# Expert stage of a vision tower on one core: threshold tables moved between the first experts' products, weights' buffers refilled by halves, fewer mark transfers, second bias added by VectorE

## Chip, cores, metric

One core of a Trainium2 chip. The metric is the device time of one execution in microseconds; the median of three runs before the change is 1846.15.

## What is computed

64 images of 3x224x224 go through a shifted patch embedding, one attention layer and a mixture of experts. The part that the change touches is the last one. Each of the 12608 tokens (64 x 197, 192 wide) goes to the expert of its largest probability; an expert takes the 1970 tokens of highest probability, all others keep their own row:

```
probs = softmax(xf @ switch_w + switch_b); prob_max = max(probs); routes = argmax(probs)
rank  = place of a token among those of its expert, by falling prob_max (ties by number)
keep  = rank < capacity                      # capacity = 1970
h = gelu(buf[e] @ w1[e] + b1[e])             # 192 -> 768
o = h @ w2[e] + b2[e]                        # 768 -> 192
out = where(keep, o, xf) * prob_max          # added to the residual
```

## The kernel before

It is written engine by engine in Bass: each engine has its own instruction list in a block, and semaphores order them. Nothing is scheduled by a tool; the order in the code is the order on the engine.

**Images** (lines 237 to 1336): a software pipeline over 64 images. Its last step writes each token's record (192 values, mean, rstd, probability, number) into DRAM, grouped by expert.

**Search** (L1618 to L1759 on VectorE, L1529 to L1584 on TensorE). For each expert the capacity's threshold probability is wanted. `pe_e` holds all probabilities, 16 rows of 788 per expert. VectorE counts those above a candidate (`count`, L1663), TensorE adds the counts over an expert's 16 rows (`total`, L1542), 23 times (STEPS). Before that, small operations make the row tables: where each of the 57 tiles (PAIRS) of 256 records begins, and which expert it has (L1685 to L1696, plan step "vals"). After the last step come: the count above the threshold (L1731), the mask of ties (L1733) and its running sum (L1735), how many ties may stay (`room`, `lim`), the number of the last kept token (`cutc`), and the table of threshold and last number per tile (`tct`, L1759), which GpSimd reads for its marks.

**Weights** meanwhile. SP loads each expert's w1 and w2 in float32 into two buffers (`weights(e)`, L1364), ScalarE copies the high halves to float16 (L1493 to L1495), GpSimd subtracts the low halves (`lows(e)`, L1414 to L1423). Between the second and third expert ScalarE writes pad records ("marks" of the end of each expert's list, L1485 to L1488) and copies the second bias to float16 (L1490); GpSimd makes its low half (L1429).

**Tiles** (`run_tiles`, L1344: eight steps written out, then a loop of eight per pass, then the rest). Step s works on several tiles at once:
- VectorE: final sums of tile s-4 (L1776: output product times kept probability plus `base`), normed rows of tile s (`normed`, L1640), low halves of the hidden layer of tile s-2 in thirds (`low`, L1766), low half of the normed rows (`remainder`, L1648), and `base` of tile s-3 (L1791).
- ScalarE: Gelu and high half in thirds of tile s-2 (`gelu` L1502, `high` L1507), between the first and second the copy of the normed rows of tile s (L1515, L1516), between the second and third the copy of the transposed rows of tile s-1 (L1523).
- TensorE: transposes of tile s-1 (`turned`, L1575), 30 products of 256 columns for the hidden layer of tile s-2 (L1597), and for the output of tile s-3 twice one product with the bias (L1609) and 18 others (L1613), all of 192 columns.
- GpSimd: nine small operations that mark tile s-3's kept tokens (L1444 to L1459), then two scattered writes of the output (L1465). SP loads the records of tile s (L1395).

TensorE waits for all high and low halves (L1581, L1582) before the first tile's product.

## Time and profile before

| | |
|---|---|
| runs | 1843.81, 1846.15, 1847.18 us |
| profiled execution | 1848.7 us, its span 1846.9 |
| busy in the span | PE 89%, DVE 78%, ACT 69%, POOL 72% |
| mean TensorE clock granted | 0.954 of full |
| images / search / tiles | to about 1349 / 1349 to 1437 / from 1437 us |

Busy shares say how much of a stretch an engine works, not who is waited for; the rows below the diff are read for that. PE is TensorE, DVE VectorE, ACT ScalarE, POOL GpSimd. A timeline row gives the start, how long the group took, the instructions (x2: two of them, from the first's start to the last's end), and in brackets the idle time before it and who ended it. The end of a VectorE or ScalarE row overlaps the start of the next, which is read first.

### The profile page before, as it was taken

What the parts mean: (1) busy time and instruction counts of PE and PEld (TensorE: products, weight loads), DVE (VectorE), ACT (ScalarE), POOL (GpSimd) and SP (SyncE); (2) the same over time, 40 slices, a digit from 0 to 9 for tenths busy, and PEclk for the clock granted to TensorE, in tenths of its full rate; (3) what the DMA queues carried; (4) which work ended last, traced back from release to release, by engine and by line L of the source; (5) the groups of instructions that cost most, each with busy time, mean ns of one, the idle gap of its engine ahead of it and who ended that gap; (6) DMA issues with size and microseconds to landing.
All of it is one profiled execution on the core that took longest, in us unless ns stands there. A gap on an engine that the chain in (4) does not pass through costs nothing. (4 is left out here: it accounts for less than half of the span.)

```text
span 1846.9 us, 64746 instructions
## 1 busy us (share of the span) xinstructions
PE 1646.8 (89%) x19512; PEld 1275.2 (69%) x19513; DVE 1446.5 (78%) x4036; ACT 1275.2 (69%) x2413; POOL 1328.1 (72%) x2410
## 2 busy tenths in 40 slices
PE   6789999999999999999999999998732999999998
PEld 5566766766667667667676676676422899999997
DVE  5578888888888888888888888888468566666665
ACT  2477777777777777777777777776422767677774
POOL 6557777777777787777777877775267467777776
PEclk9799999999999999999999999999755899999999
DMA  7122222222222222222222222221055121111110
GB/s 167 42 59 71 54 69 62 55 74 55 61 71 53 66 66 53 73 58 58 73 53 63 69 53 72 59 53 31 11 167 154 30 61 53 53 53 50 55 54 20
DMA packets 132649, 117.90 MB, mean 64 GB/s; under 512 B 11887, under 2 KB 126318, under 8 KB 132586
## 3 DMA queue, kind: packets, MB, share of 16 engines
q1 hardware_dynamic: 118665, 95.89, 21.1%
q0 software_dynamic: 11616, 19.61, 3.2%
q10 hardware_dynamic: 2304, 1.61, 0.3%
q8 instruction: 34, 0.56, 0.1%
q14 instruction: 30, 0.24, 0.0%
HBM read 86.01 MB, written 35.52 MB: 66 GB/s over the span
## 5 line engine op out<-in xcount | busy, mean ns | idle before, releaser
L1128 DVE TENSOR_REDUCE mx<-ps 128x4 f32<-128x788 f32 x384 | 374.6, 976 | 33.3 <-PE ps L873 20.0
L582 ACT ACTIVATE pt<-ps 128x788 f32<-128x788 f32 x384 | 318.4, 829 | 85.9 <-PE ps L793 85.5
L765 PE MATMUL ps<-wfs,xs 121*128 121x193 f16 x3072 | 307.3, 251 | 5.9 <-DVE xs L1022 3.3
L765 PEld LDWEIGHTS ps<-wfs,xs 121*128 121x128 f16 x3072 | 253.7, 99 | 37.1 <-issue 32.6
L1766 DVE TENSOR_TENSOR hl<-hf,hh 128x512 f16<-128x512 f32 x171 | 120.6, 705 | 138.8 <-ACT hh L1507 138.8
L1597 PE MATMUL ps<-xt,w1s 128*128 128x256 f16 x1710 | 198.4, 274 | 2.0 <-issue 1.9
L1465 POOL DMA_INDIRECT out_dram<-orow,xr x114 | 127.6, 1119 | 95.7 <-DVE orow L1776 66.8
L739 PE MATMUL ps<-wst,t 128*128 128x384 f16 (+1 forms) x1280 | 192.2, 289 | 3.7 <-DVE rb L1135 3.4
L808 PE MATMUL ps<-pt,va 128*32 128x197 f32 (+1 forms) x3072 | 170.2, 339 | 19.9 <-ACT pt L582 19.9
L793 PE MATMUL ps<-q2t,kms 64*128 64x197 f16 x1536 | 133.5, 250 | 57.3 <-ACT pt L582 54.2
L1613 PE MATMUL ps<-w2s,hh 128*128 x1368 | 181.1, 247 | 0.0
L1597 PEld LDWEIGHTS ps<-xt,w1s 128*128 x1710 | 164.7, 98 | 23.7 <-issue 3.6
L1502 ACT ACTIVATE hf<-ps 128x512 f32<-128x512 f32 x171 | 100.5, 588 | 108.3 <-PE ps L1597 108.3
L1613 PE MATMUL ps<-w2s,hl 128*128 x684 | 168.3, 246 | 0.0
L746 PE MATMUL ps<-idh,qks 128*128 128x128 f16 (+1 forms) x2304 | 165.5, 210 | 2.5 <-DVE hx L1108 1.4
L468 POOL DMA_INDIRECT records<-rec,idx x128 | 133.5, 1043 | 35.5 <-issue 32.3
L746 PEld LDWEIGHTS ps<-idh,qks 128*128 128x128 f16 (+1 forms) x2304 | 121.3, 98 | 48.9 <-issue 28.6
L793 PEld LDWEIGHTS ps<-q2t,kms 64*128 64x128 f16 x1536 | 48.3, 94 | 135.6 <-issue 77.2
L439 POOL TENSOR_TENSOR qks<-qk,qks 128x192 f16<-128x192 f32 x256 | 135.7, 550 | 7.9 <-ACT qks L612 7.9
L873 PE MATMUL ps<-kms,qt 64*128 64x197 f16 x1536 | 132.8, 251 | 6.6 <-DVE mx L1128 5.2
L1613 PEld LDWEIGHTS ps<-w2s,hh 128*128 128x128 f16 x1368 | 126.1, 97 | 9.8
L612 ACT ACTIVATE qks<-qk 128x384 f16<-128x384 f32 x128 | 66.4, 519 | 94.5 <-DVE qk L1145 94.5
(259 smaller groups left out, 4132.0 us busy)
## 6 DMA issues: line engine op xcount, KB each, us to landing
xb<-in_xt_dram SPq DMA_DIRECT2D x63, 741.1 KB
xr<-records SPq DMA_DIRECT2D x57, 196.0 KB, 2.4
hp<-hx SPq DMA_DIRECT2D x64, 96.0 KB
hr<-hp SPq DMA_DIRECT2D x64, 96.0 KB
f<-in_L_ffn_w_dram SPq DMA_DIRECT2D x8, 576.0 KB, 6.2
hp<-hx SPq DMA_DIRECT2D x64, 51.0 KB
hr<-hp SPq DMA_DIRECT2D x64, 51.0 KB
f<-in_L_ffn_w_dram SPq DMA_DIRECT2D x8, 384.0 KB, 3.7
```

The costliest lines, as they stand in the source:

```text
L439: pool.tensor_tensor(qks[:, 1 - p, t, HEADS * w:HEADS * (w + 1), 1 + w, :], src[:, w, :, :], hi[:, w, :, :], ALU.subtract).then_inc(S["qk_ ...
L468: pool.indirect_dma_start(records, bass.IndirectOffsetOnAxis(ap=idx[:, p, t:t + 1], axis=0), rec[:, p, t, :], None, bounds_check=EXPERTS * ...
L582: act.activation(pt[:, :, 2 * u:2 * u + 2, :].rearrange("p k c n -> p c k n"), ps[:, 2:4, 0:2 * TOK].rearrange("p c (k n) -> p c k n", k=2 ...
L739: last = pe.matmul(o, t1[:, q, a, t * P:(t + 1) * P], wst[:, w, c:c + n], start=(i == 0), stop=(i == 4))
L746: last = pe.transpose(half[:, i, t * P:t * P + n], qks[0:n, q, t, h:h + 2, :, :].rearrange("p h s r -> p (h s r)"), idh[0:n, 0:n])
L765: last = pe.matmul(ps[:, 6, t * 256:t * 256 + D + 1], xs[:, a, k, t * P:(t + 1) * P], wfs[:, w, k, :], start=(k == 0 and j == 0), stop=(k ...
L793: last = pe.matmul(ps[:, 2 + i, kt * TOK:(kt + 1) * TOK], kms[r, 1 - p, u, kt * P:(kt + 1) * P], q2t[r, u, 0:TOK], start=True, stop=True)
L808: last = pe.matmul(ps[32 * i:32 * i + 32, 5, 0:TOK], va[0:n, 1 - p, kt, 4 * g + i, :], pt[0:n, kt, 4 * g + i, :], start=(kt == 0), stop=(k ...
L873: last = pe.matmul(ps[:, i, q * TOK:(q + 1) * TOK], qt[r, u, q * P:(q + 1) * P], kms[r, p, u, 0:TOK], start=True, stop=True)
L1128: dve.tensor_reduce(mx[:, :, 2 * u:2 * u + 2].rearrange("p q i -> p i q"), ps[:, 0:2, 0:2 * TOK].rearrange("p i (q n) -> p i q n", q=2), A ...
L1597: last = pe.matmul(ps[:, 1 + 3 * p + f // 2, (f % 2) * PT:(f % 2 + 1) * PT], w1s[:, bass.ds(e, 1), w * FF + f * P:w * FF + (f + 1) * P], x ...
L1613: last = pe.matmul(y, a[:, 1 - p, at:at + P], w2s[:, bass.ds(e, 1), (2 * f + w) * D:(2 * f + w + 1) * D], start=False, stop=(f == FT - 1 a ...
```

## The change

- `room`, `lim` and the count of ties move on VectorE from behind the running sum into step 2 of the tiles, behind the last `low` of tile 0 (`cut_limit`); `cutc` and the table move into step 3, behind the last `low` of tile 1 (`cut_table`). The matching sums on TensorE move behind the hidden layer of tile 0 and the output of tile 0.
- `normed` and `remainder` of tiles 0 and 1 move up among the mask and the running sum.
- `weights(e)` asks for w1 when two of the three parts of expert e-2 are done, for w2 when all are. The weights of experts 6 and 7 are asked for behind the records of the first four tiles.
- GpSimd starts its low halves after "vals", without the second bias.
- Each expert's pad marks go out in one transfer of 256 rows, not two of 128.
- The second bias stays in float32, broadcast to all partitions (`fb2`), and VectorE adds it to `base`: per tile a register load of the expert's number and two fused multiply-adds. The two bias products per tile go from TensorE.
- TensorE loads the next tile's expert number in the middle of the hidden layer. ScalarE applies a Gelu to one column before the tiles.

```diff
 def weights(e):
     q = e % 2
-    wait(sp, S["f_hi"], 3 * (e - 1))
-    wait(sp, S["f_lo"], 3 * (e - 1))
+    wait(sp, S["f_hi"], 3 * (e - 2) + 2)
+    wait(sp, S["f_lo"], 3 * (e - 2) + 2)
     sp.dma_start(f1[:, q, 0, :], w1[e, 0:P, :]).then_inc(S[f"f_in{q}"], 16)
...
+    wait(sp, S["f_hi"], 3 * (e - 1))
+    wait(sp, S["f_lo"], 3 * (e - 1))
     sp.dma_start(f2[:, q, :, :], w2[e].rearrange("(f p) d -> p f d", p=P)).then_inc(S[f"f_in{q}"], 16)
...
-            for e in range(2, EXPERTS):
+            for e in range(2, EXPERTS - 2):
                 weights(e)
...
                     wait(sp, S[f"y_out{r}"], 32 * q)
+                    if isinstance(s, int) and s == 4:
+                        weights(EXPERTS - 2)
+                        weights(EXPERTS - 1)
+                        sp.dma_start(fb2[:, :, :].rearrange("p e d -> p (e d)"), b2.rearrange("e d -> (e d)").partition_broadcast(P)).then_inc(S["b2_in"], 16)
                     sp.dma_start(xr[:, r, :, :], records[bass.ds(row, PT), :].rearrange("(t p) c -> p t c", p=P)).then_inc(S[f"x4_in{r}"], 16)
...
-            pool.memset(fb2[:, :, :], 0.0).then_inc(S["f_zero"], 1)
...
-            for e in range(3):
-                lows(e)
-            pool.wait_ge(S["b2_hi"], 1)
...
-            for e in range(3, EXPERTS):
+            pool.wait_ge(S["plan"], PLAN["vals"])
+            for e in range(EXPERTS):
                 lows(e)
...
-                        for t in range(2):
-                            act.dma_start(records[bass.ds(end + t * P, P), :], padrec[:, :]).then_inc(S["tail_out"], 16)
-                    act.wait_ge(S["b2_in"], 32)
-                    act.activation(b2s[:, :, :], fb2[:, :, :], ACT.Copy).then_inc(S["b2_hi"], 1)
+                        act.dma_start(records[bass.ds(end, PT), :].rearrange("(t p) c -> p t c", p=P), padtwo).then_inc(S["tail_out"], 16)
...
+            act.activation(warm[:, :], onef[:, 0:1], ACT.Gelu)
...
-                    e = expert["last"] = load(s - 2)
+                    e = expert["last"] = expert["next"] if r != 0 and "next" in expert else load(s - 2)
...
+                        if f == FT // 2 and r != 7 and within(s, 1):
+                            expert["next"] = load(s - 1)
+                if isinstance(s, int) and s == 2:
+                    pe.wait_ge(S["plan"], PLAN["tied"])
+                    total(upto_cut[:, 1:2], c3[:, K_BEFORE:K_BEFORE + P], tied[:, CHUNK - 1:CHUNK], "sums")
+                if isinstance(s, int) and s == 3:
+                    pe.wait_ge(S["plan"], PLAN["lim"])
...
-                        pe.matmul(y, oneh[:, :], b2s[:, bass.ds(e, 1), :], start=True, stop=False)
...
+                if isinstance(s, int) and s == 3:
+                    pe.wait_ge(S["plan"], PLAN["cut_cnt"])
+                    total(upto_cut[:, 2:3], block_sum, cols["cutc"][:, :], "sums")
+                    pe.wait_ge(S["plan"], PLAN["vals_all"])
+                    total(late[:, 0:2 * PAIRS], onef[:, :], vals[:, 2:4, :].rearrange("p a n -> p (a n)"), "sums")
...
                 if within(s, 2):
                     low(2)
+                if isinstance(s, int) and s == 2:
+                    cut_limit()
+                if isinstance(s, int) and s == 3:
+                    cut_table()
...
                     for t in range(2):
                         dve.scalar_tensor_tensor(out=base[:, (r + 1) % 4, t, :], in0=xn4[:, (r + 1) % 4, t, :], scalar=keepp[:, (r + 1) % 4, 1, t:t + 1], in1=x[:, t, 0:D],
                                                  op0=ALU.mult, op1=ALU.add).then_inc(S["based"], 1)
+                    e = dve.value_load(expt[0:1, bass.ds(s - 3, 1)], min_val=0, max_val=EXPERTS - 1)
+                    for t in range(2):
+                        dve.wait_ge(S["based"], 4 * (s - 3) + 1 + t)
+                        dve.scalar_tensor_tensor(out=base[:, (r + 1) % 4, t, :], in0=fb2[:, bass.ds(e, 1), :].rearrange("p e d -> p (e d)"),
+                                                 scalar=keepp[:, (r + 1) % 4, 0, t:t + 1], in1=base[:, (r + 1) % 4, t, :],
+                                                 op0=ALU.mult, op1=ALU.add).then_inc(S["based"], 1)
```

The order of VectorE from the last count to the tiles, before (`xn` are the normed rows, `st` their halves in float16, `hl` the hidden layer's low half):

```order
L1663 TENSOR_SCALAR scr,cnt<-pe_e,lo 128x788
L1733 TENSOR_SCALAR scr<-pe_e,lo 128x788
L1735 SCALAR_TENSOR_TENSOR tied<-onef,scr 128x788
L1640 TENSOR_SCALAR xn<-xr 128x192 x2
L1739 TENSOR_SCALAR room<-ps 128x1
L1742 TENSOR_TENSOR lim<-room,ps 128x1
L1663 TENSOR_SCALAR scr,cutc<-tied,lim 128x788
L1648 TENSOR_TENSOR st<-xn,st 128x2x192
L1640 TENSOR_SCALAR xn<-xr 128x192 x2
L1749 TENSOR_SCALAR prob<-lo,c 128x1
L1751 TENSOR_SCALAR vals<-sel,prob 128x57
L1754 COPY cutc<-ps 128x1
```

and with the change (the last four rows belong to step 2 of the tiles):

```order
L1666 TENSOR_SCALAR scr,cnt<-pe_e,lo 128x788
L1643 TENSOR_SCALAR xn<-xr 128x192 x2
L1738 TENSOR_SCALAR scr<-pe_e,lo 128x788
L1651 TENSOR_TENSOR st<-xn,st 128x2x192
L1643 TENSOR_SCALAR xn<-xr 128x192 x2
L1742 SCALAR_TENSOR_TENSOR tied<-onef,scr 128x788
L1651 TENSOR_TENSOR st<-xn,st 128x2x192
L1643 TENSOR_SCALAR xn<-xr 128x192 x2
L1775 TENSOR_TENSOR hl<-hf,hh 128x512 x2
L1651 TENSOR_TENSOR st<-xn,st 128x2x192
L1775 TENSOR_TENSOR hl<-hf,hh 128x512
```

The limit's chain (`room`, `lim`, the count over `tied`) has left the stretch; the copies to `xn` and `st` of tiles 0 and 1 stand around the mask and the running sum.

VectorE in one tile of the loop, from the last third's subtraction of one step to the first `low` of the next, before:

```order
L1766 TENSOR_TENSOR hl<-hf,hh 128x512
L1791 SCALAR_TENSOR_TENSOR base<-xn,keepp,xr 128x192 x2
L1776 SCALAR_TENSOR_TENSOR orow<-ps,keepp,base 128x192 x2
L1640 TENSOR_SCALAR xn<-xr 128x192 x2
L1766 TENSOR_TENSOR hl<-hf,hh 128x512 x2
L1648 TENSOR_TENSOR st<-xn,st 128x2x192
```

and with the change (`fb` is fb2, the rows of ISA are register work):

```order
L1775 TENSOR_TENSOR hl<-hf,hh 128x512
L1804 SCALAR_TENSOR_TENSOR base<-xn,keepp,xr 128x192 x2
L1806 TENSOR_LOAD expt
L1806 ISA x2
L1809 ISA
L1809 SCALAR_TENSOR_TENSOR base<-fb,keepp,base 128x192 x2
L1785 SCALAR_TENSOR_TENSOR orow<-ps,keepp,base 128x192 x2
L1643 TENSOR_SCALAR xn<-xr 128x192 x2
```

Between the sums `base` and the final sums `orow` stand the register load and two more sums; nothing else has moved there.

## Rows read from the trace of the kernel before

**Rows 1.** Windows: busy us of PE, PEld, DVE, ACT, POOL, clock, DMA share, GB/s.
```profile
1374.00:1424.00 50.00, 13.47 (x46) 11.51 (x46) 40.26 (x164) 17.14 (x19) 31.72 (x18) 0.50 0.65 191
1500.00:1600.00 100.00, 99.30 (x1088) 90.48 (x1086) 65.63 (x145) 69.74 (x126) 72.84 (x159) 1.00 0.19 56
```

**Rows 2.** Timeline, VectorE and ScalarE, one tile: start us, us, engine, line, output<-input.
```profile
1605.17 0.69 DVE L1766 TENSOR_TENSOR hl<-hf,hh 128x512 f16<-128x512 f32 x1 [0.90 <-ACT hh L1507]
1605.78 0.74 DVE L1791 SCALAR_TENSOR_TENSOR base<-xn,keepp,xr 128x192 f32<-128x192 f32 x2
1606.56 0.74 DVE L1776 SCALAR_TENSOR_TENSOR orow<-ps,keepp,base 128x192 f32<-128x192 f32 x2
1607.22 0.66 DVE L1640 TENSOR_SCALAR xn<-xr 128x192 f32<-128x192 f32 x2
1608.08 0.51 ACT L1515 ACTIVATE st<-xn 128x384 f16<-128x384 f32 x1
1612.03 0.73 DVE L1766 TENSOR_TENSOR hl<-hf,hh 128x512 f16<-128x512 f32 x1 [0.86 <-ACT hh L1507]
```

**Rows 3.** Timeline, VectorE and GpSimd, before the search's first step.
```profile
1362.76 1.63 POOL L1419 TENSOR_TENSOR w1s<-f,w1s 128x768 f16<-128x768 f32 x1 [0.52 <-ACT w2s L1495]
1362.80 1.60 DVE L1685 TENSOR_TENSOR start<-end,ntile 128x1 f32<-128x1 f32 x1
1364.44 1.74 DVE L1687 TENSOR_SCALAR ended<-c,end 128x128 f32<-128x128 f32 x1
1366.22 2.46 DVE L1691 SCALAR_TENSOR_TENSOR sel<-c,start,ended 128x128 f32<-128x128 f32 x1
1368.72 1.53 DVE L1694 SCALAR_TENSOR_TENSOR vals<-c,vrow,sel 128x57 f32<-128x57 f32 x1
1370.17 0.24 DVE L1696 TENSOR_SCALAR vals<-sel,c 128x57 f32<-128x57 f32 x1
```

**Rows 4.** Timeline from the last count to the first product.
```profile
1423.90 1.03 DVE L1663 TENSOR_SCALAR_CACHE_REDUCE scr<-pe_e,lo 128x788 f32<-128x788 f32 x1
1425.63 1.84 POOL L1421 TENSOR_TENSOR w1s<-f,w1s 64x768 f16<-64x768 f32 x1
1426.01 3.11 DVE L1735 TENSOR_TENSOR_SCAN tied<-onef,scr 128x788 f32<-128x788 f32 x1
1427.55 3.74 POOL L1423 TENSOR_TENSOR w2s<-f,w2s 128x1152 f16<-128x1152 f32 x1
1435.95 1.01 PE L1575 MATMUL ps<-idh,st 128*128 128x128 f16 x8 [0.22 <-ACT xt L1523]
1436.94 5.44 PE L1597 MATMUL ps<-xt,w1s 128*128 128x256 f16 x30
```

**Rows 5.** The page's DMA issues: KB each, us from issue to landing.
```profile
f<-in_L_ffn_w_dram SPq DMA_DIRECT2D x8, 576.0 KB, 6.2
```

**Rows 6.** Timeline, last thirds of tiles 1, 2 and 54; GpSimd's marks of tile 0.
```profile
1436.24 0.19 POOL L1444 COPY small<-tct 128x2 f32<-128x2 f32 x1 [4.95 <-DVE tct L1759]
1438.51 0.19 POOL L1459 TENSOR_TENSOR keepp<-xr,keepp 128x2 f32<-128x2 f32 x1
1451.05 0.69 DVE L1766 TENSOR_TENSOR hl<-hf,hh 128x512 f16<-128x512 f32 x1 [0.90 <-ACT hh L1507]
1458.10 0.69 DVE L1766 TENSOR_TENSOR hl<-hf,hh 128x512 f16<-128x512 f32 x1 [0.90 <-ACT hh L1507]
1820.90 0.73 DVE L1766 TENSOR_TENSOR hl<-hf,hh 128x512 f16<-128x512 f32 x1 [0.90 <-ACT hh L1507]
```

**Rows 7.** Timeline, TensorE, the bias' product and its follower.
```profile
1608.90 0.25 PE L1609 MATMUL ps<-b2s,oneh 128*128 x1
1608.98 0.39 PE L1613 MATMUL ps<-w2s,hh 128*128 x2
```

**Rows 8.** Source view, marks' register loads (min/median/max ns); timeline, ScalarE beside them.
```profile
L1486 ACTq TENSOR_LOAD <-tails x8: 290/395/632, 1364.7 to 1377.2; - x8
1364.55 0.84 ACT L1493 ACTIVATE w1s<-f 128x768 f16<-128x768 f32 x1 [1.95 <-DMA f<-in_L_ffn_w_dram]
```

More of the change, by code:

```diff
@@ L198, in build @@
         padrec = sb("padrec", [P, REC])
+        padtwo = padrec[:, :].unsqueeze(1).broadcast_to([P, 2, REC])
+        warm = sb("warm", [P, 1])
+        late = ps[:, 7, 2 * D:512]
+        upto_cut = late[:, 2 * PAIRS:2 * PAIRS + 3]
         ended = sb("ended", [P, P])
@@ L1577, in _ @@
             turned(1, 1)
-            pe.wait_ge(S["plan"], PLAN["vals_all"])
-            total(ps[:, 5, 2 * PAIRS:4 * PAIRS], onef[:, :], vals[:, 2:4, :].rearrange("p a n -> p (a n)"), "sums")
             pe.wait_ge(S["plan"], PLAN["rows"])
@@ L1737, in _ @@
-            normed(0, 0, 0, 0)
-            dve.wait_ge(S["sums"], SUMS["g"])
-            dve.tensor_scalar(C["room"], ps[:, 3, 2:3], -1.0, float(CAP), ALU.mult, ALU.add).then_inc(S["plan"], 1)
-            dve.wait_ge(S["sums"], SUMS["before"])
-            dve.wait_ge(S["plan"], PLAN["room"])
-            dve.tensor_tensor(C["lim"], C["room"], ps[:, 4, 8:9], ALU.subtract).then_inc(S["plan"], 1)
-            dve.wait_ge(S["plan"], PLAN["lim"])
-            dve.wait_ge(S["plan"], PLAN["tied"])
@@ L1745, in _ @@
-            dve.wait_ge(S["plan"], PLAN["g_cnt"])
-            count(tied[:, :], C["lim"], ALU.is_lt, "cutc", "plan")
-            remainder(0, 0)
-            normed(1, 1, 1, 0)
-            dve.tensor_scalar(C["prob"], C["lo"], c3[:, K_SCALE:K_SCALE + 1], None, ALU.mult).then_inc(S["plan"], 1)
-            dve.wait_ge(S["plan"], PLAN["lo_prob"])
-            dve.tensor_scalar(vals[:, 2, :], sel[:, 0:PAIRS], C["prob"], None, ALU.mult).then_inc(S["plan"], 1)
-            dve.wait_ge(S["sums"], SUMS["cut"])
@@ L1753, in _, with cut_limit @@
[L1753 to L1759 removed]
+            remainder(1, 1)
+            def cut_limit():
+                dve.wait_ge(S["sums"], SUMS["before"])
+                dve.tensor_scalar(C["room"], upto_cut[:, 0:1], -1.0, float(CAP), ALU.mult, ALU.add).then_inc(S["plan"], 1)
+                dve.wait_ge(S["plan"], PLAN["room"])
+                dve.tensor_tensor(C["lim"], C["room"], upto_cut[:, 1:2], ALU.subtract).then_inc(S["plan"], 1)
+                dve.wait_ge(S["plan"], PLAN["lim"])
+                dve.wait_ge(S["plan"], PLAN["tied"])
+                dve.wait_ge(S["plan"], PLAN["g_cnt"])
+                count(tied[:, :], C["lim"], ALU.is_lt, "cutc", "plan")
+                dve.tensor_scalar(C["prob"], C["lo"], c3[:, K_SCALE:K_SCALE + 1], None, ALU.mult).then_inc(S["plan"], 1)
+                dve.wait_ge(S["plan"], PLAN["lo_prob"])
+                dve.tensor_scalar(vals[:, 2, :], sel[:, 0:PAIRS], C["prob"], None, ALU.mult).then_inc(S["plan"], 1)
@@ new lines, in cut_table @@
+            def cut_table():
+                dve.wait_ge(S["sums"], SUMS["cut"])
+                dve.wait_ge(S["plan"], PLAN["cut_cnt"])
+                dve.tensor_copy(C["cutc"], upto_cut[:, 2:3]).then_inc(S["plan"], 1)
+                dve.wait_ge(S["plan"], PLAN["cut"])
+                dve.tensor_scalar(vals[:, 3, :], sel[:, 0:PAIRS], C["cutc"], None, ALU.mult).then_inc(S["plan"], 1)
+                dve.wait_ge(S["sums"], SUMS["table"])
+                dve.tensor_copy(tct[:, :, :], late[:, 0:2 * PAIRS].rearrange("p (a n) -> p a n", a=2)).then_inc(S["plan"], 1)
+                dve.wait_ge(S["b2_in"], 16)
```

42 lines of the change are left out of this document (14 added, 28 removed).

## The prediction, made before the change was run

> **What bounds the kernel now.** I read the views in this order: the busy shares by stage, then the timeline from the last image to the first expert product, then one tile of the expert stage, engine by engine. The images (to about 1340 us) are untouched by the change. The threshold search behind them is a ping-pong of VectorE and TensorE at clock 0.50, TensorE busy 13.5 of 50 us [rows 1]. In the expert stage TensorE is 99% busy at clock 1.00, while VectorE (66%), ScalarE (70%) and GpSimd (73%) look as if they had room.
>
> That share hides something. In the expert stage VectorE and ScalarE form a closed ring, once per tile [rows 2]: VectorE subtracts the last third of a tile's hidden layer (L1766 at 1605.17), makes the two base sums (L1791, 1605.78), the two final sums (L1776, 1606.56) and the two normed halves of a later tile (L1640, ended 1607.88); only now may ScalarE start on those normed rows (L1515, 1608.08), and behind this copy in its order stand two thirds of the Gelus and the transposed copy, so that VectorE's next last third starts at 1612.03. VectorE's part is 2.71 us (1607.88 - 1605.17), ScalarE's 3.95 (1612.03 - 1608.08): together 6.66 of the 6.86 us between the two subtractions. TensorE sets the pace now, but the ring has only 0.20 us to spare.
>
> **The sum, part by part.** All against the profiled execution (span 1846.9, its time 1848.7, so 1.8 us around the span; the median of the runs is 1846.15, 2.55 lower).
>
> 1. Prelude of the search. GpSimd now waits for the row tables (plan "vals") before it makes low halves. In the trace four VectorE operations stand against GpSimd's subtractions: 1.60, 1.74, 2.46 and 1.53 us; one that falls between two of GpSimd's takes 0.24 for 128x57 [rows 3]. Alone I give the four 0.15 + 0.35 + 0.35 + 0.25 = 1.1 instead of 7.3: **-6.2 us**, all on the path, since the powers, and with them the first step of the search, come behind. Bounds -5.5 and -6.6. The trace agrees with the Trainium skill's page "SBUF — State Buffer", section "Who interferes with whom", by which a VectorE instruction with two SBUF inputs and a GpSimd instruction that reads SBUF shut each other out for a whole instruction.
>
> 2. From the last count to the first product. Now 13.04 us (1423.90 to 1436.94) [rows 4]. After: count 1.05, two normed halves 0.66 [rows 2], tie mask 1.0 (as long as the count over the same 788 columns), remainder 0.55 (384 columns where a last third's 512 take 0.69 [rows 2]), normed 0.66, scan, remainder 0.55, eight transposes at half clock 1.01. The scan's 3.11 us hold a wait for GpSimd's L1421, which ended at 1427.47; it ended itself at 1429.12, so alone it takes 1.65. Sum 7.1, with hand-overs 7.3: -5.7. What leaves this stretch is the chain room, limit, count, marks and table sums. The cover: TensorE waits for all 24 low parts. They start 1.4 us later (1364.2 instead of 1362.76 [rows 3]), but each refill is asked for earlier, and ScalarE issues 8 mark transfers instead of 16. The second weights of an expert land 6.2 us after their issue [rows 5]; with some 2.7 for ScalarE's three copies and 5.8 for GpSimd's three (1.6 + 1.6 + 2.4 and gaps), two buffers give a round of 14.7 for two experts: the last low part ends near 1376 + 3 x 14.7 = 1420. The last count begins at 1417.7, so GpSimd's last operation stands against the normed halves for a while: +0.9. **-4.8 us**, bounds -5.8 and -1 (low parts as late as 1426).
>
> 3. First tiles. The limit (some 1.9 us with its count) now stands on VectorE behind tile 0's last third, and the table behind tile 1's. Counted from the first product, the last thirds of tiles 1 and 2 begin at +14.1 and +21.2 now [rows 6]. Tile 1's slips only to about +14.9, as the ring has no base and final sums yet there. Then: subtraction 0.6, two small operations 0.4, hand-over 0.1, table sum 0.5, copy 0.3, the nine mark operations of GpSimd 2.5 (1436.24 to 1438.70) [rows 6], VectorE's base, bias, final and normed 2.8, ScalarE 3.95: tile 2's last third at +26.1. **+5.0 us**, bounds +3 and +7. ScalarE's table for the Gelu is loaded behind TensorE's first products already: 0.
>
> 4. Every tile, TensorE. Two products of the bias go, 114 in all; one starts 0.08 us before its follower [rows 7]. That is 0.165 us a tile, 9.4 us in all, if TensorE sets the pace. The earlier load of the expert's number closes no gap that I can see: 0.
>
> 5. Every tile, VectorE. Two fused multiply-adds over 128x192 are put between base and final, in the middle of the ring. The like pair, base, is busy for 0.74 and takes 0.78 to the start of the final sums [rows 2]; packed behind each other two take 0.66. I take 0.70; bounds 0.5 and 0.78. The ring becomes 2.71 + 0.70 + 0.04 for a hand-over + 3.95 = **7.40 us**, where TensorE needs 6.80. The ring sets the pace. From tile 2 to tile 54 there are 52 periods, now 362.8 us (1458.10 to 1820.90) [rows 6], 6.98 each with the loop's edges. 52 x (7.40 - 6.98) = **+21.8 us**; bounds +11 (7.2) and +35 (7.65). The saving of point 4 lies inside TensorE's new wait and counts nothing here.
>
> The new pair also needs the expert's number in a register. On ScalarE such a load takes 0.29 to 0.63 us, median 0.395, and its register work 0.15; the first begins at 1364.7, while a copy of 0.84 us begun at 1364.55 runs and two more stand in the queue [rows 8]: a sequencer goes ahead of its engine. VectorE has 1.3 us of queued work at that place, so I take 0; bound +0.55 a tile. The Trainium skill's page "DMA: Bandwidth & Descriptors", section "Latency and other measured facts", puts a floor of about 600 ns on a tensor_load; as an estimate from that page, 52 of them unhidden would make 31 us more.
>
> 6. The last two tiles have no normed rows, TensorE leads again, with 36 products instead of 38 for the output: **-1.0 us**.
>
> The other edits cost nothing: b2's broadcast goes out behind the last weights, long before tile 0's base; SP issues one transfer of marks less; four row loads ahead of the weights of experts 6 and 7 delay these by some 2 us, inside point 2's bounds.
>
> Sum: -6.2 - 4.8 + 5.0 + 21.8 - 1.0 = +14.8. Span 1861.7, profiled execution 1863.5, median 1846.15 + 14.8 = **1861.0 us**: slower.
>
> **The rivals.**
> - TensorE keeps the pace, faster. If the new pair slips into VectorE's idle time outside the ring: -6.2 - 4.8 + 4 (the late tables still reach TensorE) - 9.4 = -16.4, 1829.7. For it speak VectorE's 66%. Against it: the idle time lies ahead of L1766, which waits for ScalarE, and not between 1605.17 and 1607.88. It decides at 0.20 us: the pair must cost the ring less than that. 0.13.
> - Half a ring: 7.2 us, and all gains in full: 11.4 - 6.6 - 5.8 + 4 - 1 = +2, 1848. 0.05.
> - The register load, or GpSimd's small reads, add 0.3 to 0.55 to VectorE's part: +15.6 to +28.6, 1877 to 1890. For it: the pair reads two SBUF inputs, as the operations of [rows 3] do that stood for a whole GpSimd operation. 0.12.
> - GpSimd's low parts finish no earlier than now (1431.29) [rows 4]: the first product waits until about 1432.5 and point 2 gives nothing: +7 more, 1868. For it: the later start. Against it: the earlier refills. 0.05.
> - The forecast itself: 0.65.
>
> **How the numbers follow.** The likeliest case, with its own bounds, lies between 1850 and 1872. The end at 1882 takes in the smaller part of the register case; 1850 leaves out the faster rival and half a ring. Outside is a bit under 0.2. 0.2% (3.7 us) is about what a measurement of this kernel can tell from no change. Faster: 0.13. Same: 0.05. Slower: 0.65 + 0.12 + 0.05 = 0.82.
>
> **What would show it.** Right: the last third's subtraction recurs every 7.3 to 7.5 us; TensorE waits in each tile and its share falls to about 92%; ScalarE's copy of the normed rows starts within 0.1 us of their end, not behind its own first third; the prelude's four operations take about 1.1 us together; the first product comes near 1425.9. Wrong: a period below 7.0 with TensorE still at 99% (the ring is not closed as I read it), or above 7.6 with a gap between base sums and bias sums (the load is not hidden); low parts that end after 1425 (point 2); a wait above 7 us in the first tiles (point 3).

## The result and the profile after

The changed kernel takes 1866.72 us (median of four runs, 1864.73 to 1867.70), the kernel before 1846.66 beside it: a ratio of 1.0103, 95% interval 1.0088 to 1.0118. It is slower by 20.1 us; the forecast was 14.8 slower. The profiled execution took 1867.7 us, its span is 1865.9 (before 1846.9).

The page of the changed kernel: busy time, and the chain of work that ended last.

```profile
PE 1656.1 (89%) x19398; PEld 1253.9 (67%) x19399; DVE 1471.5 (79%) x4151; ACT 1280.1 (69%) x2413; POOL 1317.5 (71%) x2408
...
ACT 9%; DVE 7%; issue 7%; PE 2%; DVEq 2%; ACTq 0%; POOL 0%; POOLq 0%
ACT hf L1501 3%; ACT xt L1522 3%; DVE xn L1643 2%; ACT hh L1506 2%; DVE base L1809 2%; DVEq L1806 1%; ACT st L1515 1%; PE ps L1541 1%; DVE base L1804 1%; DVE orow L1785 1%; PE ps L1589 1%; PE ps L1611 0%; DVE scr L1666 0%; DVE hl L1775 0%; DVE scr L1671 0%
```

The same chain in the kernel before:

```profile
PE 22%; DVE 2%; issue 2%; ACT 0%; POOL 0%; DVEq 0%; POOLq 0%
```

TensorE's share of it falls from 22% of the span to 2%; ScalarE has 9% now and VectorE 7%. The chain follows the ring: Gelu, transposed copy, normed rows, bias sums. It also names VectorE's queue (DVEq), with the register load L1806 for 1% of the span. Whether that load costs time can't be read from this row; the run with the pair twice, below, answers it.

Windows, with the columns of [rows 1]: the prelude and search, and the same 100 us of the expert stage.

```profile
1363.00:1419.00 56.00, 15.51 (x54) 13.09 (x53) 45.29 (x182) 22.52 (x26) 41.69 (x23) 0.50 0.82 237
1500.00:1600.00 100.00, 95.48 (x986) 79.32 (x983) 69.52 (x164) 68.41 (x122) 66.57 (x148) 1.00 0.18 53
```

TensorE falls from 99.3 to 95.5% busy at the same granted clock of 1.00 (the 2.4 GHz level) [rows 1]. It makes 986 products in 100 us where it made 1088. VectorE's share rises by 4 points only. The busy shares alone would not name the bound: no engine but TensorE is above 70%.

One tile of the ring, VectorE and then ScalarE (answers to [rows 2]).

```profile
1617.80 0.73 DVE L1775 TENSOR_TENSOR hl<-hf,hh 128x512 f16<-128x512 f32 x1 [0.90 <-ACT hh L1506]
1618.45 0.74 DVE L1804 SCALAR_TENSOR_TENSOR base<-xn,keepp,xr 128x192 f32<-128x192 f32 x2
1619.11 0.73 DVE L1809 SCALAR_TENSOR_TENSOR base<-fb,keepp,base 128x192 f32<-128x192 f32 x2
1619.88 0.74 DVE L1785 SCALAR_TENSOR_TENSOR orow<-ps,keepp,base 128x192 f32<-128x192 f32 x2
1620.54 0.66 DVE L1643 TENSOR_SCALAR xn<-xr 128x192 f32<-128x192 f32 x2
...
1625.19 0.72 DVE L1775 TENSOR_TENSOR hl<-hf,hh 128x512 f16<-128x512 f32 x1 [0.90 <-ACT hh L1506]
```

```profile
1621.23 0.52 ACT L1514 ACTIVATE st<-xn 128x384 f16<-128x384 f32 x1 [1.09 <-DVE xn L1643]
1621.66 0.29 ACT L1515 ACTIVATE st<-xn 128x128 f16<-128x128 f32 x1
1621.86 0.58 ACT L1501 ACTIVATE hf<-ps 128x512 f32<-128x512 f32 x1
1622.47 0.63 ACT L1506 ACTIVATE hh<-hf 128x512 f16<-128x512 f32 x1
1623.01 1.01 ACT L1522 ACTIVATE xt<-ps 128x1024 f16<-128x1024 f16 x1
1623.91 0.59 ACT L1501 ACTIVATE hf<-ps 128x512 f32<-128x512 f32 x1
1624.53 0.63 ACT L1506 ACTIVATE hh<-hf 128x512 f16<-128x512 f32 x1
```

VectorE works without a gap from 1617.80 to 1621.20, which is 3.40 us (2.71 before). ScalarE now sits idle for 1.09 us ahead of its copy of the normed rows and starts 0.03 us after their end. Its part lasts 3.96 us to the next last third at 1625.19. The period is 7.39.

The prelude (answers to [rows 3]).

```profile
1363.81 0.15 DVE L1688 TENSOR_TENSOR start<-end,ntile 128x1 f32<-128x1 f32 x1
1364.00 0.35 DVE L1690 TENSOR_SCALAR ended<-c,end 128x128 f32<-128x128 f32 x1
...
1364.38 0.35 DVE L1694 SCALAR_TENSOR_TENSOR sel<-c,start,ended 128x128 f32<-128x128 f32 x1
1364.77 0.28 DVE L1697 SCALAR_TENSOR_TENSOR vals<-c,vrow,sel 128x57 f32<-128x57 f32 x1
...
1368.59 1.03 DVE L1666 TENSOR_SCALAR_CACHE_REDUCE scr<-pe_e,cand 128x788 f32<-128x788 f32 x1
```

The four operations take 1.13 us together instead of 7.33. The last row is the first step of the search; before, it began at 1373.79.

From the last count to the first product (answers to [rows 4]).

```profile
1418.78 1.03 DVE L1666 TENSOR_SCALAR_CACHE_REDUCE scr<-pe_e,lo 128x788 f32<-128x788 f32 x1
...
1419.74 2.72 DVE L1643 TENSOR_SCALAR xn<-xr 128x192 f32<-128x192 f32 x2
...
1419.98 2.36 POOL L1428 TENSOR_TENSOR w2s<-f,w2s 128x1152 f16<-128x1152 f32 x1
1422.38 0.62 DVE L1738 TENSOR_SCALAR scr<-pe_e,lo 128x788 f32<-128x788 f32 x1
...
1424.17 1.79 DVE L1742 TENSOR_TENSOR_SCAN tied<-onef,scr 128x788 f32<-128x788 f32 x1
...
1426.78 1.01 PE L1570 MATMUL ps<-idh,st 128*128 128x128 f16 x8 [2.01 <-DVE st L1651]
1427.79 1.46 PE L1589 MATMUL ps<-xt,w1s 128*128 128x256 f16 x6
```

It is 9.01 us instead of 13.04. The first normed pair, 0.66 us when alone, takes 2.72: it ends at 1422.46, just behind GpSimd's last low part (1422.34).

The first tiles (answers to [rows 6]): last third of tile 1, table sum and copy, first mark of tile 0, base and bias sums, last third of tile 2.

```profile
1442.64 0.69 DVE L1775 TENSOR_TENSOR hl<-hf,hh 128x512 f16<-128x512 f32 x1 [0.90 <-ACT hh L1506]
1443.75 0.48 PE L1541 MATMUL ps<-vals,onef 128*128 128x114 f32 x2 [1.51 <-DVE vals L1765]
1444.26 0.28 DVE L1767 COPY tct<-ps 128x114 f32<-128x114 f32 x1 [0.57 <-PE ps L1541]
1444.73 0.18 POOL L1444 COPY small<-tct 128x2 f32<-128x2 f32 x1 [22.39 <-DVE tct L1767]
1447.18 0.74 DVE L1804 SCALAR_TENSOR_TENSOR base<-xn,keepp,xr 128x192 f32<-128x192 f32 x2 [2.64 <-POOL small L1444]
1448.27 0.76 DVE L1809 SCALAR_TENSOR_TENSOR base<-fb,keepp,base 128x192 f32<-128x192 f32 x2 [0.35 <-DVE base L1804]
1454.38 0.72 DVE L1775 TENSOR_TENSOR hl<-hf,hh 128x512 f16<-128x512 f32 x1 [0.90 <-ACT hh L1506]
```

The last row stands 26.59 us behind the first product, 21.16 before. VectorE waits 2.64 us for the marks, which waited for the table.

The last third of tile 54; the register load on VectorE (min/median/max ns); the transfers of an expert's second weights (KB, us to landing).

```profile
1840.56 0.69 DVE L1775 TENSOR_TENSOR hl<-hf,hh 128x512 f16<-128x512 f32 x1 [0.90 <-ACT hh L1506]
```

```profile
L1806 DVEq TENSOR_LOAD <-expt x57: 300/305/551, 1447.2 to 1856.1; - x57
```

```profile
f<-in_L_ffn_w_dram SPq DMA_DIRECT2D x8, 576.0 KB, 6.7
```

From tile 2 to tile 54 it is 386.18 us, 7.43 for each of 52 periods. Most are 7.40; one in eight is 7.48 and one in eight, at the loop's edge, 7.57.

Where the 19.0 us of the two spans lie, by the starts of these rows:

| stretch | before | after | difference | forecast |
|---|---|---|---|---|
| up to the second mask of the scores | 1357.90 | 1359.26 | +1.4 | 0 |
| to the first step of the search | 15.89 | 9.33 | -6.6 | -6.2 |
| to the last count | 50.11 | 50.19 | +0.1 | 0 |
| to the first product | 13.04 | 9.01 | -4.0 | -4.8 |
| to tile 2's last third | 21.16 | 26.59 | +5.4 | +5.0 |
| 52 periods | 362.80 | 386.18 | +23.4 | +21.8 |
| to the end | 26.0 | 25.3 | -0.7 | -1.0 |

The first line is no effect of the change: in the fourteen profiles of this study the second mask begins anywhere between 1356.75 and 1360.50. So profiles are compared from that mask on, and 1 to 2 us of any difference of two single spans mean nothing.

The stretch from the last count to the first product spreads as well. Six profiles (this one and five of the runs below) have the same code there, and it takes 7.01, 7.76, 8.54, 8.54, 8.63 and 9.01 us, of which this profile's is the longest. It follows GpSimd, whose last low part ends 1.3 to 3.6 us behind the start of the last count; from there to the first product it is 5.45 to 5.75 us in all six.

### The profile page after: what moved, and what is told of

Same layout as the page of the kernel before. It is cut to its first block and busy times, and to the rows that moved or that the text cites. A ratio compares the mean times of both kernels' runs of the same rounds, so it can differ in the third digit from the quotient of the medians.

```text
span 1865.9 us, 64973 instructions
## 1 busy us (share of the span) xinstructions
PE 1656.1 (89%) x19398; PEld 1253.9 (67%) x19399; DVE 1471.5 (79%) x4151; ACT 1280.1 (69%) x2413; POOL 1317.5 (71%) x2408
## 5 line engine op out<-in xcount | busy, mean ns | idle before, releaser
L1589 PE MATMUL ps<-xt,w1s 128*128 128x256 f16 x1710 | 206.7, 275 | 12.8 <-issue 12.6
L1589 PEld LDWEIGHTS ps<-xt,w1s 128*128 x1710 | 159.9, 98 | 48.0 <-issue 25.7
```

The costliest lines, as they stand in the source:

```text
L1589: last = pe.matmul(ps[:, 1 + 3 * p + f // 2, (f % 2) * PT:(f % 2 + 1) * PT], w1s[:, bass.ds(e, 1), w * FF + f * P:w * FF + (f + 1) * P], x ...
```

## The experiments

The theory: a closed chain (VectorE's last third, base, bias, final sums and normed rows; then ScalarE's seven operations) sets the pace at 7.40, where TensorE would need 6.80 or less, and the pair of bias sums is what made it longer than TensorE's work. The main rivals: something else of the change slows every tile; VectorE is short of time as such, wherever the pair stands; the register load or the ports shared with GpSimd cost the time. All ratios are to the kernel before, run on the same chip.

### One part undone, one part alone

**The bias by TensorE again** (the changed kernel, with b2's halves made and multiplied as before):

```
+                        pe.matmul(y, oneh[:, :], b2s[:, bass.ds(e, 1), :], start=True, stop=False)
...
-                    e = dve.value_load(expt[0:1, bass.ds(s - 3, 1)], min_val=0, max_val=EXPERTS - 1)
-                    for t in range(2):
-                        dve.wait_ge(S["based"], 4 * (s - 3) + 1 + t)
...
```

> The changed kernel with the second bias back on TensorE, as in the kernel before (b2s made in the prelude, two products a tile, no pair of sums on VectorE); tables, refills and marks stay changed. Theory (the ring of VectorE and ScalarE sets the pace, and the pair is what lengthened it): the ring is back at 6.66 us, TensorE leads again with 6.98 us a tile, 52 x (6.98 - 7.43) = -23 us against the changed kernel: 1843 to 1844 us, 3 us faster than the kernel before, because the earlier first product (-9 us) and the later tables (+5.4) stay. Rival (the later tables or GpSimd's lows slow every tile): a period that stays above 7.2 and 1855 us or more.

Measured: 1848.7 us, ratio 1.0003 (0.9995 to 1.0012). The pair is what slows each tile: the period falls from 7.43 to 7.055. But it was to be 6.98, and the time 5 us less; the period makes 3.9 of that. Its tiles show where: in the loop passes the two around an edge take 7.50 and 7.71, where the kernel before has 7.50 and 6.97. The rest of the change costs something at the edge that the ring had hidden. Tile 2's last third also comes 1.2 us later behind the second mask than in the changed kernel, with the halves of the second bias made again.

**The pair alone**, in the kernel before (with b2's broadcast ahead of it, and without its halves):

```
-                        pe.matmul(y, oneh[:, :], b2s[:, bass.ds(e, 1), :], start=True, stop=False)
...
+                    e = dve.value_load(expt[0:1, bass.ds(s - 3, 1)], min_val=0, max_val=EXPERTS - 1)
+                    for t in range(2):
+                        dve.wait_ge(S["based"], 4 * (s - 3) + 1 + t)
...
```

> The kernel before with nothing but the second bias moved to VectorE (broadcast load, register load, two sums behind the base sums; no products of the bias on TensorE). Theory: period 7.40 to 7.43 instead of 6.98, 52 x 0.42 to 0.45 = +22 to +23 us, the last tiles -0.7: 1867 to 1869 us, about as slow as the whole change. Rival (the pair hides, and something else of the change costs the time): TensorE's 9.4 us come in, 1837 us. Rival (the pair is worse where GpSimd's marks come sooner or later): a period outside 7.3 to 7.5.

Measured: 1865.68 us, ratio 1.0099 (1.0084 to 1.0113), period 7.425 as in the whole change (7.427). It is 1 to 3 us under the expected 1867 to 1869. Less work stands in its prelude (no zeroed b2, no b2 halves): the search begins 11.99 us behind the second mask instead of 15.89, and the first product comes 2.7 us earlier behind that mask. This one part makes nearly the whole loss.

### The pair's length, and its place

**The pair twice.** The second time it writes into a tile that nobody reads.

```
+                    for t in range(2):
+                        dve.scalar_tensor_tensor(out=dup[:, t, :], in0=fb2[:, bass.ds(e, 1), :].rearrange("p e d -> p (e d)"),
+                                                 scalar=keepp[:, (r + 1) % 4, 0, t:t + 1], in1=xn4[:, (r + 1) % 4, t, :],
...
```

> The changed kernel with the pair of sums made twice, the second time into a tile of its own that nobody reads. Theory of the ring: each pair adds its 0.70 us to every period: 8.07 to 8.10 instead of 7.40, 52 x 0.68 = +35 us, 1900 to 1903 us. Rival (the pair's first instance was slow for another reason than its length, such as the register load): a second one adds less than 0.5 a tile, under 1893 us. Rival (ports): more than 0.8 a tile.

VectorE of that run, two last thirds and what lies between them.

```profile
1623.67 0.73 DVE L1776 TENSOR_TENSOR hl<-hf,hh 128x512 f16<-128x512 f32 x1 [0.90 <-ACT hh L1507]
1624.32 0.73 DVE L1805 SCALAR_TENSOR_TENSOR base<-xn,keepp,xr 128x192 f32<-128x192 f32 x2
1624.98 0.73 DVE L1810 SCALAR_TENSOR_TENSOR base<-fb,keepp,base 128x192 f32<-128x192 f32 x2
1625.64 0.73 DVE L1814 SCALAR_TENSOR_TENSOR dup<-fb,keepp,xn 128x192 f32<-128x192 f32 x2
1626.41 0.74 DVE L1786 SCALAR_TENSOR_TENSOR orow<-ps,keepp,base 128x192 f32<-128x192 f32 x2
...
1631.73 0.73 DVE L1776 TENSOR_TENSOR hl<-hf,hh 128x512 f16<-128x512 f32 x1 [0.90 <-ACT hh L1507]
```

Measured: 1904.34 us (one run), 1.3 above the forecast, and a period of 8.093, as forecast. The extra pair takes 0.66 from start to start and lengthens the period by 0.67: each piece put there is paid in full. The first pair, with the register load ahead of it, follows the base sums at the same 0.66 as the second pair, which has no load, so the load is not in it. A port shared with GpSimd was to show as more than 0.8 a tile, and it does not.

**The sums off the ring.** Base sums, register load and pair stand between the first and second third instead of behind the last:

```
                     low(0)
+                    if not isinstance(s, int) or s > 3:
+                        sums()
                     low(1)
...
```

> The changed kernel with the base sums, the register load and the pair put between the first and the second third of the low parts, where VectorE waits for ScalarE; same work, other place. Theory: VectorE's part of the ring falls from 3.40 to 1.97 us (without 618.45 to 619.88 of tile 24), the ring to 5.96, so TensorE leads with 36 products, 6.70 us inside the loop and 6.81 with its edges: 52 x (6.81 - 7.43) = -32 us: about 1834 to 1835 us. Rival (VectorE or a port between it and GpSimd is short of time as such, wherever the pair stands): period 7.2 or more, 1855 us or more. Rival (the register load is no longer hidden there): second third later by 0.4, still beside TensorE: no change of the time.

Measured: 1843.27 us, ratio 0.9976 (0.9968 to 0.9985), 23 us under the changed kernel with the same work, so VectorE is not short of time as such. The forecast of it missed by 9: its period is 6.980 and not 6.81. Two tiles at each edge (7.35 and 7.50) are part of that, as in the first run; besides, others alternate between 6.69 and 6.98 (one is 7.05), for which TensorE shows only short stops under "issue". What these are stays open.

**ScalarE's order alone.** The copies of the normed rows go behind the second third; VectorE is untouched:

```
+                if within(s, 2):
+                    gelu(1)
+                    high(1)
                 if within(s, 0):
                     act.wait_ge(S["xn4"], 2 * (s + 1))
...
-                if within(s, 2):
-                    gelu(1)
-                    high(1)
```

> The changed kernel with nothing changed but ScalarE's order: the copies of the normed rows stand behind the second third's Gelu and high part instead of ahead of them. VectorE keeps the pair in its place. Theory of the ring: ScalarE's part of it falls from 3.96 to some 2.8 us, the ring to 6.2, TensorE leads with 6.81 a tile: 52 x -0.62 = -32 us, about 1834 to 1836 us. Rival (VectorE's added work itself costs the time, not its place in a closed chain): no change, 1866 us.

VectorE, then ScalarE, of that run.

```profile
1605.95 0.74 DVE L1785 SCALAR_TENSOR_TENSOR orow<-ps,keepp,base 128x192 f32<-128x192 f32 x2
1606.61 0.66 DVE L1643 TENSOR_SCALAR xn<-xr 128x192 f32<-128x192 f32 x2
...
1610.57 0.69 DVE L1775 TENSOR_TENSOR hl<-hf,hh 128x512 f16<-128x512 f32 x1 [1.51 <-ACT hh L1506]
```

```profile
1605.46 0.60 ACT L1501 ACTIVATE hf<-ps 128x512 f32<-128x512 f32 x1 [1.61 <-PE ps L1589]
...
1607.24 0.63 ACT L1506 ACTIVATE hh<-hf 128x512 f16<-128x512 f32 x1
1607.78 0.51 ACT L1517 ACTIVATE st<-xn 128x384 f16<-128x384 f32 x1
```

Measured: 1837.8 us, ratio 0.9942 (0.9928 to 0.9955). No instruction was removed, and 29 us went. ScalarE's copy no longer waits for the normed rows (they end at 1607.27, it starts at 1607.78 behind its own work), and its idle time now stands ahead of the first Gelu, on TensorE. The chain is open, and the tiles take 6.69, but for the two around an edge (7.45 and 7.50): so the period is 6.873 and not 6.81, and the time 2 us above the forecast. This is the clearest proof that the loss was an order, not a load.

### TensorE's early load of the expert's number

In the three runs above where TensorE leads, a second long tile stands behind each loop edge. Both kernels make two loads at the head of a pass, 1.1 us apart in these runs. The change adds a load in the middle of the hidden products for the next step; in the first step of a pass it comes as the third one, 2.9 to 3.0 us behind the second.

**As before, at the head of each step** (with ScalarE's new order):

```
-                    e = expert["last"] = expert["next"] if r != 0 and "next" in expert else load(s - 2)
+                    e = expert["last"] = load(s - 2)
...
-                        if f == FT // 2 and r != 7 and within(s, 1):
-                            expert["next"] = load(s - 1)
```

> The run with ScalarE's copies behind the second third (1837.8 us), and TensorE's expert number loaded at the head of each step again, as in the kernel before, instead of in the middle of the products of the step ahead. In that run's trace the tile behind each loop edge takes 7.50 us instead of 6.69, as TensorE stands 0.62 us within its products for the second load since the edge; the kernel before has one long tile at each edge, not two. Theory: the 0.8 go at six edges (-5 us) and some 0.05 to 0.1 a tile come back (6.86 and 6.96 alternate in the kernel before): 1833 to 1837 us, periods of 6.7 and 6.8 with one of 7.4 in eight. Rival (the second long tile is due to something else of the loop): it stays, and the time rises by 2 to 4 us.

Measured: 1831.1 us, ratio 0.9906 (0.9891 to 0.9921); period 6.789 instead of 6.873. The tile behind the edge takes 6.76 instead of 7.50, and the other tiles stay at 6.69 with the load at their head.

**The added load moved into the output products**, in the first step of a pass only (again with ScalarE's new order):

```
-                        if f == FT // 2 and r != 7 and within(s, 1):
+                        if f == FT // 2 and r not in (0, 7) and within(s, 1):
...
                         y = ps[:, 7, t * D:(t + 1) * D]
+                        if t == 1 and r == 0 and within(s, 1):
+                            expert["next"] = load(s - 1)
```

> The run with ScalarE's copies behind the second third (1837.8 us), and only in the first step of each loop pass the next expert's number loaded between the two halves of the output products, where TensorE's queue is deeper, instead of within the hidden products. Theory: the second long tile of each edge (7.50) falls to 6.7: 6 x -0.8 = -5 us, 1833 us. Rival (any second load that soon behind the edge stalls TensorE): the stall moves to the output products, no change, 1838 us.

Measured: 1834.97 us, ratio 0.9935 (0.9921 to 0.9948), which the intervals don't tell from the 0.9942 without this edit. The tile decides: it takes 7.36 instead of 7.50, not 6.7. The stall moved with the load: in the trace two neighbouring output products start 0.67 us apart around it. So the rival holds in that the added load stalls TensorE wherever it stands in that step. That it does so because it is a load so soon behind another is not shown, and the changed kernel's own trace speaks against it. TensorE's hidden products there, in the tile that is shown above:

```profile
1617.58 2.35 PE L1589 MATMUL ps<-xt,w1s 128*128 128x256 f16 x20
1620.18 1.28 PE L1589 MATMUL ps<-xt,w1s 128*128 128x256 f16 x10 [0.25 <-issue]
```

The load starts at 1619.44, 7.4 us behind the one before it, and still TensorE idles for 0.25 us until the product behind it starts, 0.74 us after the load. Such a gap of 0.20 to 0.26 stands in five of the eight tiles of a pass in this kernel, where TensorE has just waited for the ring. In the run with ScalarE's new order the same load leaves a gap of 0.43 in the first step of a pass, again with the product 0.78 us behind the load, and none in the later tiles, where the products go on meanwhile. Taken together, what seems to count is how many products stand queued when the load starts; this reading comes from the traces, and no run varies it alone.

**The early load alone**, in the kernel before:

```
-                    e = expert["last"] = load(s - 2)
+                    e = expert["last"] = expert["next"] if r != 0 and "next" in expert else load(s - 2)
...
+                        if f == FT // 2 and r != 7 and within(s, 1):
+                            expert["next"] = load(s - 1)
```

> The kernel before with nothing but TensorE's expert number loaded in the middle of the step ahead. Theory (from the runs with the bias back on TensorE): the tile behind each loop edge takes 7.7 instead of 6.98 us, six or seven times, 4 to 5 us in all: 1851 to 1852 us. Rival (the load ahead closes a gap in each tile): periods of 6.86 throughout, 1844 us.

TensorE's hidden products at an edge of that run, as two pieces, then as one piece in the kernel before.

```profile
1649.01 2.40 PE L1597 MATMUL ps<-xt,w1s 128*128 128x256 f16 x20 [0.32 <-issue]
1651.85 1.28 PE L1597 MATMUL ps<-xt,w1s 128*128 128x256 f16 x10 [0.44 <-issue]
```

```profile
1647.44 3.49 PE L1597 MATMUL ps<-xt,w1s 128*128 128x256 f16 x30 [0.32 <-issue]
```

Measured: 1852.41 us, ratio 1.0032 (1.0020 to 1.0045): 5.5 us slower. This part of the change costs nothing in the changed kernel, where TensorE waits for the ring anyway (its period of 7.427 is the 7.425 of the pair alone), and 5 us as soon as that wait goes.

### The prelude and the first tiles

**GpSimd's wait alone**, in the kernel before:

```
             pool.wait_ge(S["padrec"], 1)
+            pool.wait_ge(S["plan"], PLAN["vals"])
```

> The kernel before, where only GpSimd waits for the row tables before its low halves. Theory: the four operations in the prelude fall from 7.3 to 1.1 us and the search begins 6.5 us after the two masks' end instead of 15.9 less 6.5 = 9.3 to 9.4 us behind the second mask (before: 15.9); but its low parts, begun later and refilled as before, end no sooner than 1432, so TensorE waits for them and the first product gains only 3 us of the 6.5: about 1844 us. Rival (GpSimd's low parts do not bound the first product): first product 6.5 earlier, 1841 us.

Measured: 1843.79 us, ratio 0.9986 (0.9977 to 0.9995). The search begins 9.66 us behind the second mask (15.89 before), the low parts end at 1430.73, the first product comes at 1433.66: 4.0 us earlier, counted from the second mask. So a third of the 6.2 us gained ahead of the search is lost again. The trace shows the place: the normed pair of tile 1 takes 4.13 us beside GpSimd's last low parts and ends at 1430.85, and its copies and transposes stand ahead of the first product. GpSimd holds TensorE up by way of VectorE; it is not TensorE's own wait for the low parts, as the theory had it.

**Whole refills**, in the changed kernel:

```
-                wait(sp, S["f_hi"], 3 * (e - 2) + 2)
-                wait(sp, S["f_lo"], 3 * (e - 2) + 2)
+                wait(sp, S["f_hi"], 3 * (e - 1))
+                wait(sp, S["f_lo"], 3 * (e - 1))
...
```

> The changed kernel with each weights' buffer refilled as a whole again. Theory: first weights of an expert queue ahead of its second ones again, three rounds of some 2 us: GpSimd's low parts end at 1426 to 1428 instead of 1422.3, the first product comes 0 to 1.5 us later than 1427.8 (it waits for VectorE's two remainders until 1427 anyway): 1866.7 to 1868.5 us. Rival (the halves were what brought the first product forward): 4 us or more, 1871 us.

Measured: 1868.67 us, ratio 1.0121 (1.0105 to 1.0136), against 1.0103 for the change. The low parts end at 1425.74 and the first product comes at 1429.40; counted from the last count, 12.93 us instead of 9.01. So the halves are worth 3.9 us in the traces, where the code with halves spreads over 7.01 to 9.01 for this stretch, and 2 in the medians, whose intervals overlap; the stretch ahead of the mask differs by 2.3 in the two profiles. The median lies just outside the forecast, the traces nearer to the rival. What the theory left out shows in the trace: with the low parts still running, the normed pair of tile 1 takes 4.13 us instead of 0.66 and ends at 1425.86, just behind the last low part, so scan, remainder and transposes come later too. The theory had taken VectorE's part as fixed.

**The tables ahead of the first product again**, in the changed kernel (VectorE's and TensorE's code of the kernel before for them):

```
-                if isinstance(s, int) and s == 2:
-                    cut_limit()
-                if isinstance(s, int) and s == 3:
-                    cut_table()
...
```

> The changed kernel with the threshold tables made ahead of the first product again, as in the kernel before; everything else stays changed. Theory: between the last count and the first product stand 13.04 us as before, less 1.3 that the scan no longer waits: 11.7, so the first product comes 2.7 us later than in the changed kernel (1430.5 instead of 1427.8); but tile 2's last third comes 21.2 us behind it instead of 26.6: -5.4. Together -2.7 us against the changed kernel, 1864 us: the move of the tables costs more than it brings. Rival (the move pays, as TensorE works meanwhile): 1869 to 1872 us, tile 2's last third later than 1454.4.

Measured: 1861.94 us, ratio 1.0076 (1.0063 to 1.0090). The first product comes 11.05 us behind the last count (9.01 in the changed kernel) and tile 2's last third 20.83 behind the first product (26.59). The move of the tables brings 2.0 and costs 5.8: a loss of 3.7 us by these two profiles. Counted from GpSimd's last low part, which takes out most of the spread, the first product comes after 8.07 us with the tables ahead and after 5.45 to 5.75 with them behind: 2.3 to 2.6 brought, and a loss of 3.1 to 3.4. The medians differ by 4.8.

### The version that beats both

The changed kernel with three edits shown above: the tables ahead, ScalarE's order, TensorE's load at the head.

> The changed kernel with the three findings together: the threshold tables ahead of the first product, ScalarE's copies behind the second third, TensorE's expert number loaded at the head of each step. The pair of bias sums stays on VectorE in its place, the refills by halves and the single mark transfers stay. Theory: 1831.1 (without the tables ahead) less the 3.7 us that the tables ahead brought between the last count and tile 2 in the run that had them ahead: 1827 to 1828 us, some 20 us (1.1%) faster than the kernel before. Rival (with the quicker ring TensorE leads, and late tables cost less there): 1830 to 1831 us.

Measured: 1829.28 us, ratio 0.9908 (0.9893 to 0.9923): 17.7 us faster than the kernel before beside it, 37 faster than the change. Its hundred microseconds of the expert stage, and its chain:

```profile
1500.00:1600.00 100.00, 99.21 (x1094) 92.28 (x1093) 74.80 (x176) 72.81 (x133) 73.18 (x162) 1.00 0.18 55
```

```profile
PE 22%; issue 2%; DVE 2%; ACT 0%; POOL 0%; DVEq 0%; POOLq 0%; ACTq 0%
```

TensorE leads again at 99% [rows 1], now with the pair of sums beside it on VectorE. What the tables add to this is not resolved: the median is 1.8 us lower than without them, but so is, by 1.1, that of the kernel before beside it, and the two ratios (0.9908 and 0.9906) are the same within their intervals. In the traces it is 31.0 us from the last count to tile 2's last third with the tables ahead and 33.8 without; but the two other profiles with the open ring and the late tables have 32.0 and 32.3. Counted from GpSimd's last low part it is 29.2 with the tables ahead and 29.5 to 30.9 without: 0.4 to 1.7 less, where the closed ring had 3.1 to 3.4. The time of 1829.28 lies between the forecast (1827 to 1828) and its rival (1830 to 1831), by which late tables cost less once TensorE leads; the traces are on the rival's side.

## Why the prediction was right, and where its sizes were off

**The bound and the ring (point 5).** The mechanism held in each row that was named for it: the last third recurs every 7.40 us, ScalarE's copy starts 0.03 us behind the normed rows, and TensorE's share fell, though to 95% and not to 92. The term was +21.8 and measured +23.4, the largest of the misses: the longer tiles of a loop pass, 7.48 and 7.57, stay on top of 7.40, as the extra of the loop's edge had stayed on top of 6.86; the forecast took 7.40 as if it held the edges already, against 6.98 that did. The register load cost nothing: 0.305 us in the median (0.395 on ScalarE [rows 8]), and VectorE goes from base sums to bias sums in 0.66 us, as from one pair to the next where no load stands between. Only in tile 0, where VectorE had waited for the marks and had nothing queued, does a gap of 0.35 stand between them. The Trainium skill's page "DMA: Bandwidth & Descriptors", section "Latency and other measured facts", has about 600 ns as the floor of such a load; the loads on VectorE took 0.30 to 0.55 here, so the measurement decides, and in the steady tile none of it shows.

**The prelude (point 1)** came as forecast: the four operations went to 1.13 us (1.1 was said), and 15.89 to 9.33 is 0.4 better than the term. The stall came back where point 2 had put it, at the normed pair, and was larger there: 2.1 us beside GpSimd's last operation instead of 0.9. The normed rows have one tensor as input, not two. The Trainium skill's page "SBUF — State Buffer", section "Who interferes with whom", names tensor_scalar, which they are, among the operations that can take the ports shared with GpSimd; the 2.72 us for a pair of 0.66 agree.

**The first product (point 2)** was forecast 8.2 us behind the last count and came at 9.01, near 1427.8 and not 1425.9. The low parts ended at 1422.34 instead of 1420, since ScalarE could copy the first weights 3.65 us later than before (1363.63 and 1359.98; 1.36 of it is the image stage) and a 576 KB transfer landed in 6.7 instead of 6.2. The tie mask took 0.62 and not 1.0, the scan 1.79 and not 1.65. So the term measured -4.0 for -4.8; in five other profiles with the same code it is -4.4 to -6.0, so this size is right only as far as 2 us of spread allow. The cover is not quite as described: what holds the first product is VectorE's chain behind the stalled normed pair, not TensorE's wait for the low parts, which ended 5.45 us earlier.

**First tiles (point 3)**: +5.4 for +5.0. The way there was as described, with the extra gap of 0.35 for the register load in tile 0.

**Hidden savings (point 4)**: TensorE's two products fewer count nothing, as forecast; where the ring is open and the number loaded at the head, they show, with a period of 6.789 for the 6.80 of the forecast. The earlier load of the expert's number closes no gap, as was said, and opens one; that it is worth 0 holds only under a ring that hides it. It costs 5.5 us where TensorE leads. The rival in which TensorE keeps the pace was priced at 1829.7 and lacked that: it would have been near 1835, as an estimate from these two numbers.

**The tail (point 6)**: -0.7 for -1.0, a term that was named without its working: two tiles at the 0.165 us of point 4 make 0.33.

**The whole.** Behind the second mask the profiles differ by 17.6 us, for a forecast of 14.8. Of the rest to the measured 20.1, 1.4 lies in the image stage of the two profiled executions, which the change does not touch, and 1.1 in how these two stand to their medians.

## What to carry to other kernels

Follow a closed chain through the engines' orders before you move work onto an engine with a third of its time free: here VectorE at 66% had 0.20 us, and 0.69 put into it cost 20 us, while the same work with one block of ScalarE's order exchanged cost nothing and let TensorE's saving through. When a change mixes parts, look for what one part's loss hides: the early register load was free only while TensorE waited. A table moved behind the first products is not made cheaper by that: ask who waits for it next (here VectorE's base sums of tile 0, for the marks). And count a stretch from the event that sets it: from the last count, equal code spread over 2 us, from GpSimd's last low part over 0.3.

## What the runs showed of the hardware

- A register load on TensorE takes 0.30 us, and where TensorE ran dry meanwhile the next hidden product started 0.74 to 0.80 us after a load in the middle of them. The idle time was 0.40 to 0.44 us in the first step of a loop pass (0.67 between the starts of neighbouring output products) and 0.20 to 0.26 in five of eight tiles of the changed kernel, where TensorE waits for the ring. In the later tiles of a pass of the runs where TensorE leads there was none: with ScalarE's new order they take 6.69, and so they do with the loads at the head of each step.
- GpSimd's low parts held VectorE's normed copies up although these read one tensor: a pair of 0.66 us took 2.72 in the changed kernel, and 4.13 in the run with whole refills and in the one where GpSimd alone waits.
- TensorE's granted clock stayed at 1.00 while it stood idle 4.5% of the time, a piece of it in nearly every tile (the window from 1500 to 1600).
- The image stage, which no edit here aims at, ends up to 3.8 us apart from profile to profile (second mask at 1356.75 to 1360.50), and the stretch from the last count to the first product takes 7.01 to 9.01 us with equal code.
